# Mixture of experts: result rows for four tiles at once, expert numbers loaded for eight, loop unrolled by eight

## The diff under test

The loop over tiles is unrolled by eight. The slot rows have eight buffers instead of four; the rings of weights and of results keep four. The numbers of the result rows are worked out for four tiles in four operations instead of three operations for each tile, at the third and the seventh tile of the eight, for the group of four that comes next. Expert numbers are loaded for eight tiles at once.

```diff
-QUAD = 4
+UNROLL, RING, ROWS_AT = 8, 4, 2
...
-        xg = [carve(ROW) for _ in range(QUAD)]
+        xg = carve(UNROLL, ROW)
...
-        own_row = [carve(TOP) for _ in range(2)]
-        dest_f = [carve(1) for _ in range(2)]
-        dest_i = [carve(1).bitcast(mybir.dt.int32) for _ in range(QUAD)]
+        own_row = carve(RING, TOP)
+        dest_f = carve(RING)
+        dest_i = [carve(RING).bitcast(mybir.dt.int32) for _ in range(2)]
...
             def load_slots(p, first, last):
-                for i in range(QUAD):
-                    n = QUAD * p + i
-
-                    wait_apart(sp, dest_step, 3 * (n - QUAD + 1))
+                for i in range(UNROLL):
+                    n = UNROLL * p + i
+
+                    wait_apart(sp, dest_step, 4 * (2 * p + i // RING - 1))
+                    wait_apart(sp, xt_full, n - UNROLL + 1)
...
-            def result_rows(p, i):
-
-                n = QUAD * p + i
-                dve.wait_ge(xg_loaded[i], 16 * (p + 1))
-                nc.vector.scalar_tensor_tensor(own_row[i % 2], xg[i][:, D:D + TOP], own_c[:, bass.ds(n, 1)], xg[i][:, D + TOP:],
-                                               ALU.is_equal, ALU.mult).then_inc(dest_step, 1)
-                dve.wait_ge(dest_step, 3 * n + 1)
-                nc.vector.tensor_reduce(dest_f[i % 2], own_row[i % 2], AX.X, ALU.add).then_inc(dest_step, 1)
-                dve.wait_ge(dest_step, 3 * n + 2)
-                ge(dve, y_sent[i], 16 * p)
-                nc.vector.tensor_scalar(dest_i[i], dest_f[i % 2], float(OUTSIDE), None, ALU.add).then_inc(dest_step, 1)
+            def result_rows(p, h):
+
+                g = 2 * p + h
+                for i in range(RING):
+                    dve.wait_ge(xg_loaded[RING * h + i], 16 * (p + 1))
+                mine = xg[:, RING * h:RING * (h + 1), :]
+                nc.vector.tensor_tensor(own_row, mine[:, :, D:D + TOP],
+                                        own_c[:, bass.ds(RING * g, RING)].unsqueeze(2).to_broadcast([P, RING, TOP]),
+                                        ALU.is_equal).then_inc(dest_step, 1)
+                dve.wait_ge(dest_step, 4 * g + 1)
+                nc.vector.tensor_tensor(own_row, own_row, mine[:, :, D + TOP:], ALU.mult).then_inc(dest_step, 1)
+                dve.wait_ge(dest_step, 4 * g + 2)
+                nc.vector.tensor_reduce(dest_f, own_row, AX.X, ALU.add).then_inc(dest_step, 1)
+                dve.wait_ge(dest_step, 4 * g + 3)
+                for i in range(RING):
+                    ge(dve, y_sent[i], 16 * (g - 1))
+                nc.vector.tensor_scalar(dest_i[h], dest_f, float(OUTSIDE), None, ALU.add).then_inc(dest_step, 1)
...
             def quad(p, first, last):
-                for i in range(QUAD):
-                    if i < QUAD - 1:
+                for i in range(UNROLL):
+                    if i < UNROLL - 1:
                         take_slots(p, i + 1)
                     elif not last:
                         take_slots(p + 1, 0)
-                    result_rows(p, i)
+                    if i == ROWS_AT:
+                        result_rows(p, 1)
+                    elif i == ROWS_AT + RING and not last:
+                        result_rows(p + 1, 0)
                     if i > 0:
                         take_results(p, i - 1)
                     elif not first:
-                        take_results(p - 1, QUAD - 1)
+                        take_results(p - 1, UNROLL - 1)
                     if i == 0:
-                        expert = experts_of(QUAD * p + 2, QUAD - 2 if last else QUAD)
-                    if i < QUAD - 2:
+                        expert = experts_of(UNROLL * p + 2, UNROLL - 2 if last else UNROLL)
+                    if i < UNROLL - 2:
                         take_weights(p, i + 2, expert[i])
                     elif not last:
-                        take_weights(p + 1, i + 2 - QUAD, expert[i])
+                        take_weights(p + 1, i + 2 - UNROLL, expert[i])
...
+            result_rows(0, 0)
             take_slots(0, 0)
-            pairs(dve, quad, SLOT_TILES // QUAD)
-            take_results(SLOT_TILES // QUAD - 1, QUAD - 1)
+            pairs(dve, quad, SLOT_TILES // UNROLL)
+            take_results(SLOT_TILES // UNROLL - 1, UNROLL - 1)
```

More of the change, by code:

```diff
@@ L242, in post_ln_stack @@
         weights = carve(EXPERTS, WGT)
-        w_t = [carve(WGT) for _ in range(QUAD)]
+        w_t = [carve(WGT) for _ in range(RING)]
         router = carve(EXPERTS)
@@ L265, in post_ln_stack @@
         pay_i = [carve(TOP).bitcast(mybir.dt.int32) for _ in range(2)]
-        xg = [carve(ROW) for _ in range(QUAD)]
+        xg = carve(UNROLL, ROW)
         xgT = [carve(P) for _ in range(2)]
         hid = [carve(FT, P) for _ in range(2)]
-        own_row = [carve(TOP) for _ in range(2)]
-        dest_f = [carve(1) for _ in range(2)]
-        dest_i = [carve(1).bitcast(mybir.dt.int32) for _ in range(QUAD)]
-        y_t = [carve(D) for _ in range(QUAD)]
+        own_row = carve(RING, TOP)
+        dest_f = carve(RING)
+        dest_i = [carve(RING).bitcast(mybir.dt.int32) for _ in range(2)]
+        y_t = [carve(D) for _ in range(RING)]
         f_st = [carve(TPC, 6) for _ in range(2)]
@@ L388, in post_ln_stack @@
         pay_done, sent = sem("row_ready"), [sem(f"rows_sent{j}") for j in range(2)]
-        xg_loaded = [sem(f"slots_loaded{j}") for j in range(QUAD)]
+        xg_loaded = [sem(f"slots_loaded{j}") for j in range(UNROLL)]
         w_ready, xt_full, xt_ready = sem("tile_weights_ready"), sem("slots_transposed"), sem("slotsT_ready")
@@ L392, in post_ln_stack @@
         y_full, y_ready, dest_step = sem("expert_out_full"), sem("expert_out_ready"), sem("result_row_steps")
-        y_sent = [sem(f"results_sent{j}") for j in range(QUAD)]
+        y_sent = [sem(f"results_sent{j}") for j in range(RING)]
         yk_loaded = [sem(f"results_loaded{j}") for j in range(2)]
@@ L521, in load_slots @@
             def load_slots(p, first, last):
-                for i in range(QUAD):
-                    n = QUAD * p + i
-                    wait_apart(sp, dest_step, 3 * (n - QUAD + 1))
+                for i in range(UNROLL):
+                    n = UNROLL * p + i
+                    wait_apart(sp, dest_step, 4 * (2 * p + i // RING - 1))
+                    wait_apart(sp, xt_full, n - UNROLL + 1)
                     src = slots_v[n] if first or last else slots_v[bass.ds(n, 1)].rearrange("o p w -> p (o w)")
-                    sp.dma_start(xg[i], src).then_inc(xg_loaded[i], 16)
-            pairs(sp, load_slots, SLOT_TILES // QUAD)
-            for i in range(QUAD):
-                sp.wait_ge(y_sent[i], 16 * SLOT_TILES // QUAD)
+                    sp.dma_start(xg[:, i, :], src).then_inc(xg_loaded[i], 16)
+            pairs(sp, load_slots, SLOT_TILES // UNROLL)
+            for i in range(RING):
+                sp.wait_ge(y_sent[i], 16 * SLOT_TILES // RING)
             res_v = results.rearrange("(t p k) d -> p t (k d)", p=P, k=TOP)
@@ L890, in transpose_slots @@
             def transpose_slots(p, i):
-                n = QUAD * p + i
+                n = UNROLL * p + i
                 pe.wait_ge(xg_loaded[i], 16 * (p + 1))
                 ge(pe, xt_ready, n - 1)
-                nc.tensor.transpose(xt_ps[i % 2], xg[i][:, 0:D], ident).then_inc(xt_full, 1)
+                nc.tensor.transpose(xt_ps[i % 2], xg[:, i, 0:D], ident).then_inc(xt_full, 1)
             def up(p, i):
-                n = QUAD * p + i
+                n = UNROLL * p + i
                 pe.wait_ge(w_ready, n + 1)
@@ L901, in up @@
                 for m in range(FT):
-                    last = nc.tensor.matmul(h_ps[i % 2][:, m, :], w_t[i][:, m * P:(m + 1) * P], xgT[i % 2],
+                    last = nc.tensor.matmul(h_ps[i % 2][:, m, :], w_t[i % RING][:, m * P:(m + 1) * P], xgT[i % 2],
                                             start=True, stop=True)
@@ L910, in down @@
                 for k in range(FT):
-                    last = nc.tensor.matmul(y_tps[i % 2], hid[i % 2][:, k, :], w_t[i][:, FF + k * D:FF + (k + 1) * D],
+                    last = nc.tensor.matmul(y_tps[i % 2], hid[i % 2][:, k, :], w_t[i % RING][:, FF + k * D:FF + (k + 1) * D],
                                             start=k == 0, stop=k == FT - 1)
@@ L924, in quad @@
                     elif not first:
-                        down(p - 1, QUAD - 1)
+                        down(p - 1, UNROLL - 1)
             pe.wait_ge(slots_known, 1)
             transpose_slots(0, 0)
-            pairs(pe, quad, SLOT_TILES // QUAD)
-            down(SLOT_TILES // QUAD - 1, QUAD - 1)
+            pairs(pe, quad, SLOT_TILES // UNROLL)
+            down(SLOT_TILES // UNROLL - 1, UNROLL - 1)
         @block.tensor
@@ L1181, in quad @@
                         last_ = nc.scalar.activation(hid[i % 2][:, m, :], h_ps[i % 2][:, m, :], ACT.Gelu,
-                                                     bias=w_t[i][:, 2 * FF + m:2 * FF + m + 1])
```

(29 more changed lines are left out.)

## The computation

```python
    def _L1_ffn_ref(x, keys, w1, b1, w2, b2, rw, rb):
        ...
        logits = -dist2 + jnp.einsum('bld,ed->ble', x, rw) + rb
        topv, topi = jax.lax.top_k(logits, TOP_K)          # 4 of 16 experts
        w = jax.nn.softmax(topv, axis=-1)
        hidden = jax.nn.gelu(jnp.einsum('bld,efd->blef', x, w1) + b1, approximate=False)
        exp_out = jnp.einsum('blef,edf->bled', hidden, w2) + b2
        sel = jnp.take_along_axis(exp_out, topi[..., None], axis=2)
        fused = jnp.sum(w[..., None] * sel, axis=2)
        return fused
```

## Where the time went without the edit

| | before |
|---|---|
| median of 3 runs | 3717.44 us (3710.31 to 3719.03) |
| the profiled execution | 3719.28 us, span 3717.4 us |
| experts' tile loop | from about 3018 to 3596 us of the span |
| 3100 to 3500 us: TensorE busy | 93% (372.15 us), granted clock 1.00 |
| 3100 to 3500 us: VectorE, ScalarE, GpSimd busy | 79%, 54%, 48% |
| L1579 weight copy, over the kernel | x272, mean 761 ns |
| DMA share in the loop | 0.23 |

### Its profile

The page is one execution under the profiler, slowest core; times in us unless marked ns, Lnnn a source line. Parts: engine busy times, 40 slices in busy tenths (PEclk is TensorE's granted clock), DMA queues, the critical chain, the costliest instruction groups (busy, mean ns, idle before and its releaser), DMA issues.

```text
span 3717.4 us, 62844 instructions
## 1 busy us (share of the span) xinstructions
PE 2746.6 (74%) x17595; PEld 2173.1 (58%) x17690; DVE 2425.9 (65%) x4820; ACT 1873.8 (50%) x4665; POOL 1779.3 (48%) x1536
## 2 busy tenths in 40 slices
PE   5898898898899999577777777776300049999960
PEld 3566666666688888455555555554300049999960
DVE  2566656666424333499999999998500057777779
ACT  2566656666544444477777777774000025555530
POOL 1111211111235444478888887785177754444431
PEclk8899989999999999799999999998555579999985
DMA  9000000000000000233222333331311112222235
GB/s 277 22 6 4 4 4 6 4 4 3 1 1 0 0 0 0 102 137 136 122 121 122 136 136 136 136 132 67 96 55 53 54 55 63 63 64 63 64 95 166
DMA packets 148002, 252.12 MB, mean 68 GB/s; under 512 B 21056, under 2 KB 117324, under 8 KB 139633
## 3 DMA queue, kind: packets, MB, share of 16 engines
q1 hardware_dynamic: 131056, 216.87, 17.1%
q0 software_dynamic: 16896, 34.64, 2.8%
HBM read 192.66 MB, written 59.83 MB: 68 GB/s over the span
## 4 chain that ended last, share of the span: by engine, by line
DVE 22%; issue 14%; PE 13%; POOL 3%; DVEq 3%; ACT 2%; DMA 0%; POOLq 0%; SPq 0%; ACTq 0%
DVE ps L1387 13%; PE ps L902 5%; PE ps L911 5%; POOL gathered L1858 3%; DVEq L1571 2%; DVE arena L1397 2%; DVE arena L1579 1%; PE ps L814 1%; DVE arena L1428 1%; DVE arena L1645 1%; PE ps L823 1%; ACT ps L1126 1%; PE ps L879 1%; ACT L1117 1%; DVE arena L1650 0%
## 5 line engine op out<-in xcount | busy, mean ns | idle before, releaser
L814 PE MATMUL ps<-arena,cst 128*128 128x256 f32 x2048 | 540.7, 411 | 198.6 <-DVE arena L1397 198.5
L1789 POOL TENSOR_TENSOR arena<-arena 128x1024 f32<-128x1024 f32 x256 | 597.3, 2355 | 95.2 <-DVE ps L1387 87.9
L1181 ACT ACTIVATE arena<-ps,arena 128x128 f32<-128x128 f32 x1088 | 311.1, 369 | 642.3 <-PE ps L902 642.3
L1387 DVE TENSOR_TENSOR_SCAN ps<-ps,arena 128x1024 f32<-128x1024 f32 x256 | 585.7, 2288 | 7.6 <-POOL arena L1789 6.5
L814 PEld LDWEIGHTS ps<-arena,cst 128*128 128x128 f32 x2048 | 394.1, 201 | 329.6 <-DVE arena L1397 275.1
L1126 ACT ACTIVATE ps<-arena 128x255 f32<-128x255 f32 x1024 | 426.2, 462 | 0.8
L1868 POOL DMA_INDIRECT results<-arena x272 | 272.8, 1003 | 311.2 <-DVE arena L1603 186.4
L1685 POOL TENSOR_TENSOR qT<-arena 128x512 fp32r<-128x512 f32 x64 | 81.4, 1272 | 596.0 <-ACT arena L956 596.0
L962 ACT ACTIVATE arena<-ps,arena 128x128 f32<-128x128 f32 (+1 forms) x1024 | 347.4, 430 | 20.9 <-DVE arena L1223 20.9
L894 PE MATMUL ps<-cst,arena 128*128 128x128 f32 x272 | 74.6, 274 | 360.4 <-DMA arena<-gathered 360.4
L902 PE MATMUL ps<-arena 128*128 128x128 f32 x2176 | 294.1, 278 | 43.6 <-DVE arena L1579 38.5
(11 more groups left out here) (202 smaller groups left out, 5455.3 us busy)
## 6 DMA issues: line engine op xcount, KB each, us to landing
arena<-bc_rows SPq DMA_DIRECT2D x64, 2048.0 KB, 9.2
gathered<-arena SPq DMA_DIRECT2D x34, 544.0 KB, 7.7
arena<-gathered SPq DMA_DIRECT2D x272, 68.0 KB, 1.9
arena<-results SPq DMA_DIRECT2D x16, 1024.0 KB, 5.2
results<-arena POOLq DMA_INDIRECT x272
arena<-L_attn_x SPq DMA_DIRECT2D x32, 128.0 KB, 2.1
arena<-L_ffn_w SPq DMA_DIRECT2D x1, 4096.0 KB, 14.3
arena<-L_ffn_w SPq DMA_DIRECT2D x16, 256.0 KB, 5.1
```

The costliest lines, as they stand in the source:

```text
L814: last = nc.tensor.matmul(y_ps[h], ident, hc[q % RING_OUT][:, s, :], start=False, stop=quad == QUADS - 1 and s == SG - 1)
L1181: last_ = nc.scalar.activation(hid[i % 2][:, m, :], h_ps[i % 2][:, m, :], ACT.Gelu, bias=w_t[i][:, 2 * FF + m:2 * FF + m + 1])
L1387: nc.vector.tensor_tensor_scan(dA_ps[q % 2].rearrange("p s l -> p (s l)"), dA_ps[q % 2].rearrange("p s l -> p (s l)"), dBu[q % RING_IN].re ...
L1789: nc.gpsimd.tensor_tensor(dBu[q % RING_IN], b_all[j][:, SG * quad:SG * (quad + 1), :], du_s[:, h, :].unsqueeze(1).to_broadcast([P, SG, SEQ ...
```

## Measured

Run time stayed within half a per cent, up by 0.31%.

The kernel after the change took 3730.42 us (median of 17 runs, 3716.86 to 3737.06), the kernel before 3716.98 us in the same session (17 runs, 3706.63 to 3731.45). The ratio is 1.0031, with a 95% interval of 1.0018 to 1.0043: about 0.3% slower. The profiled execution of after took 3732.33 us, with a span of 3730.4 us.

A forecast was written before the change was run, and what follows sets the result against it. TensorE sets the experts' stage's time, waiting on VectorE's weight copy behind the expert-number load. A loss of 7 to 14 us there, plus 0 to 3 us for writes, other stages unchanged, led to 3727 us, range 3696 to 3743.

The forecast's parts named there:

- the loop's share: Experts' loop: TensorE loses 0.2 to 0.4 us per eight tiles, 34 times, 7 to 14 us in all.
- The other stages don't change: Stages outside the experts' loop: the change leaves them as they were, so no term was given for them.
- The price of a number: VectorE's load ahead of weight copy L1579: about 0.3 us per expert number, so eight cost 2.2 to 2.45 us.
- TensorE's stop: Experts' loop: TensorE's wait for the weight copy grows to about 1.8 or 2.0 us per eight tiles, from 2 x 0.75.
- The row work ahead of the copy: VectorE, ahead of the first weight copy: removing the result-row operations there gains about 0.1 us.
- The wait for writes: Result rows wait for a write issued two steps earlier, perhaps delaying VectorE once in eight tiles: 0 to 3 us in all.
- The other side: Load: four extra numbers cost almost nothing, every second 0.75 us stall goes, about 3690 us; faster by over 0.3% given 0.21.

## Afterwards

### Why the prediction was right, and where it was not

The prediction said 3727 us, slower more likely than faster, because loading eight expert numbers at once would cost TensorE more than two loads of four. Measured were 3730.42 us and a ratio of 1.0031 (1.0018 to 1.0043). The direction and the mechanism in the loop hold; the loop's share was too large, and a part of the total came from where the prediction expected nothing. That the total fell within 3.5 us of the forecast is in part luck: the loop gave 4.1 us of the roughly 10 us forecast for it, and the rest of the difference lies outside it.

**The main cause.** In the experts' loop VectorE stops to load expert numbers into registers, and TensorE waits for the weight copy behind it. Four numbers kept the copy waiting 1.09 us, eight keep it 1.98 us. TensorE lost 0.75 us twice in eight tiles and now loses 1.64 us once, which makes 16.88 us of 16.80. VectorE waits less in all than before, 1.98 us against 2 x 1.09 us. But 0.34 us of each wait don't reach TensorE, which is still busy with other products of the step; two loads gave that twice and one load gives it once. Four loops tell the parts of the change apart. With the rows tile by tile, going from four numbers to eight took the loop from 574.3 to 576.1 us. With the rows grouped (and everything unrolled by eight) and the numbers still in fours it took 569.3 us, 5.0 us less than before, and going to eight took it to 578.5 us. So the load of eight costs 9.1 us there, the rest of the change gains 5.0 us, and the whole loop is 4.1 us longer, which is 0.11% of the kernel. That part is shown.

**The rest of the 0.31% is not the loop's.** 8.8 of the 13.0 us between the two profiled executions lie ahead of the loop, in stages that the change leaves alone. "The other stages don't change" is right of their work and missed their spread: two executions of the kernel before differ by 20.8 us there, with a mean granted clock in attention of 0.94 and 0.91. In the later of the two TensorE spent 51.2 us more at the lower of its two levels (1.2 GHz), and attention ended 24.2 us later. Unrolling by eight as such doesn't bring it: the kernel unrolled like after, with its numbers in fours, had the earliest start of the loop of all eight traces. A second measurement of after gave 1.0015 (0.9997 to 1.0032), which holds the loop's 0.11% and the 0.31% of the first alike. The first interval doesn't reach down to 0.11%, but the median of the kernel before alone lay between 3717.0 and 3724.2 us from session to session. Whether something bound to the program adds 0.1 to 0.2% outside the loop stays open.

**The price of a number.** The prediction put it at 0.3 us or a little more, from two rows of the kernel before: a load of two numbers kept the copy waiting 0.41 us, one of four 1.09 us. So it had eight numbers at 2.2 to 2.45 us. Measured were 1.98 us. From the start of the addition to the start of the copy it took 1.38 us with four and 2.27 us with eight, so 0.22 us for each further number. The two rows overstated it, since the load of four stood inside the loop and that of two behind it. Like for like, the loads behind the loop took 0.70 us with two numbers before and 1.65 us with six after, 0.24 us for each:

```profile
3590.13 0.29 DVE L1610 TENSOR_TENSOR arena<-ps,arena 128x128 f32<-128x128 f32 x1 [0.61 <-PE ps L912]
3591.78 0.76 DVE L1580 COPY arena<-arena 128x1156 f32 x1 [1.36 <-issue]
```

The Trainium skill, in "Runtime: NRT & Kernel Launch", section "Instruction fetch mechanics", gives about 200 ns for each register that is loaded, even in bulk, for the loads that the runtime puts in. The 0.22 us measured here, for values loaded from SBUF, lies near it.

**TensorE's stop.** The prediction had TensorE stop for 1.8 to 2.0 us in eight tiles; measured were 1.64 us. That is the term that was mis-sized, by the price of a number: the loss for eight tiles came out at 0.08 us (16.88 against 16.80 us) instead of 0.2 to 0.4 us. Over the loop that makes 2.8 us instead of 7 to 14 us. The pauses below add 1.8 us, and the first and last bodies take back about 0.5 us.

**The row work ahead of the copy.** The prediction counted 0.1 us as gained, because the result rows no longer stand ahead of the copy that waits for the load. It gained nothing: VectorE's addition starts 0.20 us behind TensorE's product at the start of a body before and after. With the numbers in fours and the rows grouped, the load in the middle of the body had its addition start at 0.09 us, and TensorE lost 0.50 us there instead of 0.75 us. The change left the one load at the start, where this wasn't had; why the start of a body is slower stays open.

**The wait for writes.** Result rows now wait for a write of results issued two steps earlier. The prediction gave this 0 to 3 us, as a small delay once in eight tiles. It costs nothing in an ordinary body, and 1.2 and 0.6 us in the two bodies where GpSimd pauses about 4 us. With the rows worked out one step later both long bodies were gone and the loop was 2.5 us shorter. The size fits and the way it comes about was another.

**The other side.** The prediction's strongest rival was that the four further numbers cost almost nothing, and that the kernel ends near 3690 us. They don't hide behind the first four: they cost 0.9 us.

### What to carry to other kernels

A load of values into registers was a stop of its engine here, and the stop grew with each value, so batching saved only a small fixed part (0.2 us in eight tiles). It also joined two short waits, each partly hidden from TensorE, into one long one. First put such a load where the engine is idle: one number in each step, ahead of a wait, gave 0.65% (ratio 0.9935, 0.9922 to 0.9948), where loads behind the wait gave 5.0 us of the loop in fours (with the rows grouped) and cost 4.1 us in eights, each against the kernel before. Work taken off an engine gives little back where the chain passes through that engine at one step only: VectorE lost 61 us of work in 400 us and the loop grew. When a change is worth 0.1%, measure the stage in the trace and run the unchanged kernel again beside it: the loop repeated within 0.2 us here, while the stages ahead of it moved by 20 us.

### What the runs showed of the hardware that was not expected

- GpSimd pauses for 3.4 to 4.0 us between two writes of results, twice in the loop, and no wait in the profile explains it. In all eight traces it is ahead of the 114th and the 224th of the 272 writes, so it goes with their count and not with the time: the pauses lie 231 us apart in before and 218 us apart with one number loaded per step. They cost nothing in the kernel before, where a result row waits for the write of results that were added three steps earlier, and 1.2 and 0.6 us in after, where it was two steps. With one number loaded per step TensorE stood idle for 1.98 us behind a pause, and the granted clock was 0.72 in the next 6 us.
- In a body of eight tiles with two loads of four numbers, VectorE's copy started 1.39 us behind the addition at the start of the body and 1.25 us behind it in the middle.
- The granted clock in attention, on unchanged code and data, was 0.91 in one execution and 0.94 in another, and the stages up to the experts ended 20.8 us apart. The time at the lower level (1.2 GHz) was 170.7 and 119.5 us of 950 us.
